# A first layer normalisation in place in four buffers, with the means and variances of the first eight quads made by ScalarE instead of VectorE

### Which function is being tuned?

```python
def _layernorm(x, axis=-1, eps=1e-05):
    m = jnp.mean(x, axis=axis, keepdims=True)
    v = jnp.var(x, axis=axis, keepdims=True)
    return (x - m) / jnp.sqrt(v + eps)

def reference(x, src, dst, ...):
    edge_index = jnp.stack([src, dst])
    h = jnp.maximum(_layernorm(x, axis=-1), 0.0)
    x = x + _L0_gnn_ref(h, edge_index, ...)     # 3 layers: mean over edges, two products, bias, layernorm, relu, residual
    h = jnp.maximum(_layernorm(x, axis=-1), 0.0)
    x = x + _L1_gnn_ref(h, ..., src, dst)       # 3 layers: mean over edges, two products, bias, relu
    return x
```

### Which lines change?

The rows are normalised in place, in X, XR, G and OUT in turn, so that there are four buffers where there were two pairs; a buffer is loaded again when its own quad has been stored, and the store of the next quad is issued before that wait. For quads 0 to 7 ScalarE makes the negative mean (a Copy with scale -1/D and an accumulated output) and the sum of the squared differences (a Square with the negative mean as bias), four passes each for a quad, with the passes of the next quad ahead of the normalisation of this one; VectorE makes only the reciprocal and the product. From quad 8 on VectorE makes the moments as before. The loop with the permutation steps covers quads 8 to 15, and quads 16 to 19 follow without them, as before. Hunks that only give the waits on a_stored four buffers are left out.

```diff
@@ -62,6 +62,9 @@
         N_CONSTS = 12
         A_COUNT = 2
         A_MID = A_COUNT + 2
+        ROWS = 4
+        GROUPS = NQ // ROWS
+        assert NQ % ROWS == 0 and 2 * A_COUNT == ROWS and 2 * A_MID == 2 * ROWS
         STEPS = EC // (2 * A_COUNT * CB)
         assert EC == 2 * A_COUNT * CB * STEPS and NQ == 4 + 4 * (NQ // 2 - A_MID - 2)
         diff_i = sb("diff_i", [P, P], I32)
...
@@ -179,8 +182,8 @@
         put_r = flat_y[:, 0:4 * EK].rearrange("p (c t) -> p c t", t=4)
         ub = flat_y[:, 4 * EK:4 * EK + 7 * NT].rearrange("p (k c) -> p k c", k=7)
         cnt_pb = flat_y[:, 4 * EK + 7 * NT:4 * EK + 8 * NT]
-        row_in = [X[:, :, :, :].rearrange("p q c k -> p q (c k)"), XR[:, :, :]]
-        row_out = [G[:, :, :], OUT[:, :, :]]
+        sums = sb("sums", [P, 2, 2, QUAD], F32)
+        rows_in_place = [X[:, :, :, :].rearrange("p q c k -> p q (c k)"), XR[:, :, :], G[:, :, :], OUT[:, :, :]]
         T = sb("T", [P, 2, D], F32)
         next_w = T[0:EP, :, :].rearrange("p a d -> p (a d)")[:, 0:EC * K].rearrange("p (c k) -> p c k", k=K)
         gstage = sb("gstage", [P, QUAD], I32)
...
@@ -252,13 +255,15 @@
         w_high = sem("w_high")
         w_low = sem("w_low")
         quads_ready = sem("quads_ready")
-        a_loaded = [sem(f"a_loaded{b}") for b in range(2)]
+        a_loaded = [sem(f"a_loaded{b}") for b in range(ROWS)]
         a_stats = sem("a_stats")
         a_link = sem("a_link")
+        a_link2 = sem("a_link2")
+        a_summed = sem("a_summed")
         a_std = sem("a_std")
         a_norm = sem("a_norm")
         a_out = sem("a_out")
-        a_stored = [sem(f"a_stored{b}") for b in range(2)]
+        a_stored = [sem(f"a_stored{b}") for b in range(ROWS)]
         x_staged = sem("x_staged")
         y_staged = sem("y_staged")
         y_loaded = [sem(f"y_loaded{j}") for j in range(QUAD)]
...
@@ -425,17 +430,17 @@
         @block.sync
         def _(sp):
             def load_rows(b, row):
-                sp.dma_start(row_in[b], x[ds(row, QUAD * P), :].rearrange("(p c) d -> p c d", c=QUAD)).then_inc(a_loaded[b], 16)
+                sp.dma_start(rows_in_place[b], x[ds(row, QUAD * P), :].rearrange("(p c) d -> p c d", c=QUAD)).then_inc(a_loaded[b], 16)
 
             def store_rows(s, b, row):
                 wait_alone(sp, a_out, QUAD * (s + 1))
-                sp.dma_start(H[0][ds(row, QUAD * P), :].rearrange("(p c) d -> p c d", c=QUAD), row_out[b]).then_inc(a_stored[b], 16)
+                sp.dma_start(H[0][ds(row, QUAD * P), :].rearrange("(p c) d -> p c d", c=QUAD), rows_in_place[b]).then_inc(a_stored[b], 16)
 
             sp.wait_ge(pads_set, 2)
             for ends, wide in ((src, src_w), (dst, dst_w)):
                 sp.dma_start(wide[0:EP - 1, :], bass.AP(ends.tensor, 0, [[EC, EP - 1], [1, EC + K]])).then_inc(edges_loaded, 16)
                 sp.dma_start(wide[EP - 1:EP, 0:EC], bass.AP(ends.tensor, (EP - 1) * EC, [[EC, 1], [1, EC]])).then_inc(edges_loaded, 16)
-            for b in range(2):
+            for b in range(ROWS):
                 load_rows(b, QUAD * P * b)
             def load_weights(l, part=None):
                 wa, wb = (W_l[l], W_r[l]) if l < LA else (Ws_neigh[l - LA], Ws_self[l - LA])
...
@@ -461,18 +466,24 @@
                     sp.dma_start(H[l][TOP - P:TOP, :].rearrange("p (a d) -> p a d", a=2),
                                  zeros[:, 0:D // 2].unsqueeze(1).broadcast_to([P, 2, D // 2])).then_inc(zero_rows, 16)
 
-            with sp.Fori(0, NQ // 2 - 2) as i:
-                for b in range(2):
-                    s = 2 * i + b
-                    store_rows(s, b, QUAD * P * s)
-                    load_rows(b, QUAD * P * (s + 2))
-            for s in range(NQ - 4, NQ - 2):
-                store_rows(s, s % 2, QUAD * P * s)
-                load_rows(s % 2, QUAD * P * (s + 2) if s + 2 < NQ - 1 else N - QUAD * P)
-            store_rows(NQ - 2, 0, QUAD * P * (NQ - 2))
-
-            sp.wait_ge(a_stored[0], 16 * (NQ // 2))
-            store_rows(NQ - 1, 1, N - QUAD * P)
+            store_rows(0, 0, 0)
+
+            def store_and_load(g):
+
+                for b in range(ROWS):
+                    s = ROWS * g + b + 1
+                    store_rows(s, (b + 1) % ROWS, QUAD * P * s)
+                    wait_alone(sp, a_stored[b], 16 * g + 16)
+                    load_rows(b, QUAD * P * (s + ROWS - 1) if not isinstance(g, int) or b < ROWS - 1 else N - QUAD * P)
+
+            with sp.Fori(0, GROUPS - 2) as g:
+                store_and_load(g)
+            store_and_load(GROUPS - 2)
+            for s in range(NQ - ROWS + 1, NQ - 1):
+                store_rows(s, s % ROWS, QUAD * P * s)
+
+            sp.wait_ge(a_stored[(NQ - 2) % ROWS], 16 * GROUPS)
+            store_rows(NQ - 1, ROWS - 1, N - QUAD * P)
 
             def load_tile(l, q, j):
 
...
@@ -1257,29 +1268,44 @@
                 last = nc.scalar.copy(next_w[:, :, k], src_w[:, k:k + EC])
             last.then_inc(next_built, 1)
 
-            def normalise(i, b, free):
-
-                s = 2 * i + b
-                act.wait_ge(a_stats, s + 1)
-                nc.scalar.activation(ms[:, b, 0, :], mv[:, b, :, 1], ACT.Sqrt, bias=eps[:, 0:1]).then_inc(a_std, 1)
+            def normalise(g, b):
+
+                s, two = ROWS * (g if isinstance(g, int) else g + 2) + b, b % 2
+                if not isinstance(g, int):
+                    act.wait_ge(a_stats, ROWS * g + b + 1)
+                    nc.scalar.activation(ms[:, two, 0, :], mv[:, two, :, 1], ACT.Sqrt,
+                                         bias=eps[:, 0:1]).then_inc(a_std, 1)
                 act.wait_ge(a_norm, s + 1)
-                if free:
-
-                    act.wait_ge(a_stored[b], 16 * i)
                 for j in range(QUAD):
-                    nc.scalar.activation(row_out[b][:, j, :], row_in[b][:, j, :], ACT.Relu, bias=ms[:, b, 2, j:j + 1],
-                                         scale=ms[:, b, 1, j:j + 1]).then_inc(a_out, 1)
-
-
-            for b in range(2):
-                normalise(0, b, False)
-            with act.Fori(1, A_MID) as i:
-                for b in range(2):
-                    normalise(i, b, True)
+                    nc.scalar.activation(rows_in_place[b][:, j, :], rows_in_place[b][:, j, :], ACT.Relu,
+                                         bias=ms[:, two, 2, j:j + 1], scale=ms[:, two, 1, j:j + 1]).then_inc(a_out, 1)
+
+
+            spare = [work[:, k, :] for k in range(5)] + [V[:, :], XG[:, 0, :], XG[:, 1, :]]
+
+            def sum_rows(g, b):
+
+                s, two = ROWS * g + b, b % 2
+                act.wait_ge(a_loaded[b], 16 * g + 16)
+                for k, (func, scale, bias) in enumerate(((ACT.Copy, -1.0 / D, None), (ACT.Square, 1.0, 0))):
+                    for j in range(QUAD):
+                        shifted = {} if bias is None else {"bias": sums[:, two, bias, j:j + 1]}
+                        nc.scalar.activation(spare[QUAD * k + j], rows_in_place[b][:, j, :], func, scale=scale,
+                                             accum_out=sums[:, two, k, j:j + 1], **shifted).then_inc(a_summed, 1)
+                    act.wait_ge(a_summed, QUAD * (2 * s + k + 1))
+                nc.scalar.activation(ms[:, two, 0, :], sums[:, two, 1, :], ACT.Sqrt, bias=eps[:, 0:1],
+                                     scale=1.0 / D).then_inc(a_std, 1)
+
+            act.wait_ge(consts_made, N_CONSTS)
+            sum_rows(0, 0)
+            for s in range(2 * ROWS):
+                if s + 1 < 2 * ROWS:
+                    sum_rows((s + 1) // ROWS, (s + 1) % ROWS)
+                normalise(s // ROWS, s % ROWS)
             split_weights()
-            with act.Fori(A_MID, NQ // 2) as i:
-                for b in range(2):
-                    normalise(i, b, True)
+            with act.Fori(0, GROUPS - 2) as k:
+                for b in range(ROWS):
+                    normalise(k, b)
 
             act.wait_ge(quads_ready, 1)
             qh, nh = first_heavy(act)
...
@@ -1472,33 +1498,41 @@
                 v.tensor_tensor(oh_b[:, b, :, 1, :], oh_b[:, b, :, 0, :], bc_in(self_b[:, cols], NT),
                                 ALU.mult).then_inc(cnt_built, 1)
 
-            def moments(i, b):
-                s = 2 * i + b
-                if not isinstance(i, int) or i > 0:
+            def moments(k, b):
+                s, two = ROWS * (k + 2) + b, b % 2
+                dve.wait_ge(a_out, QUAD * (s - 1))
+                dve.wait_ge(a_loaded[b], 16 * (k + 2) + 16)
+                for j in range(QUAD):
+                    v.bn_stats(mvb[:, two, j, :], rows_in_place[b][:, j, :]).then_inc(a_link, 1)
+                wait_alone(dve, a_link, (QUAD + 1) * (ROWS * k + b) + QUAD)
+                for j in range(QUAD):
+                    last = v.bn_aggr(mv[:, two, j, :], mvb[:, two, j, :])
+                last.then_inc(a_stats, 1)
+
+            def scales(k, b):
+                s, two = ROWS * (k + 2) + b, b % 2
+                dve.wait_ge(a_std, s + 1)
```

(76 more changed lines are left out.)

### What does the profiler show before the change?

How to read it: one execution, slowest core, us unless ns; L and a number is a source line. 1 busy time by engine, 2 the same in 40 slices (tenths; PEclk the granted TensorE clock), 3 DMA queues, 4 the chain that set the end, 5 groups by cost and what they waited for, 6 DMA issues and landing times.

```text
span 2480.3 us, 48340 instructions
## 1 busy us (share of the span) xinstructions
PE 2247.6 (91%) x10954; PEld 1825.5 (74%) x10955; DVE 1643.3 (66%) x3191; ACT 1187.7 (48%) x2555; POOL 943.8 (38%) x1081
## 2 busy tenths in 40 slices
PE   2245999998999998988999899999999999999998
PEld 1244777787887887656888788888788888877786
DVE  8875997777998777978777544444444445665454
ACT  2344565455665555989777533333333334112222
POOL 0573745554553221675644400211401110563333
PEclk9956999999999999999999999999999999999999
DMA  7475664453855443999888854544745453896553
GB/s 251 171 272 175 191 187 132 123 155 107 230 157 153 125 148 104 261 287 277 211 204 228 211 178 162 151 125 139 217 161 161 123 147 124 266 295 191 165 164 106
DMA packets 211643, 448.59 MB, mean 181 GB/s; under 512 B 29359, under 2 KB 32231, under 8 KB 206450
## 3 DMA queue, kind: packets, MB, share of 16 engines
q1 hardware_dynamic: 152674, 308.18, 36.7%
q0 software_dynamic: 58896, 139.64, 25.2%
HBM read 279.54 MB, written 168.66 MB: 181 GB/s over the span
## 4 chain that ended last, share of the span: by engine, by line
PE 66%; DVE 12%; issue 8%; DMA 5%; ACT 5%; POOL 1%; SPq 1%; DVEq 1%; POOLq 0%; ACTq 0%
PE bank L1162 19%; PE bank L1164 19%; PE bank L1163 19%; PE bank L1128 6%; PE bank L1154 3%; DVE work L1842 2%; DMA X<-h 2%; DVE work L1847 2%; DVE work L1885 1%; DMA X<-in_x 1%; DVE xlo L1829 1%; DVE mvb L1481 1%; ACT work L1342 1%; ACT work L1331 1%; DMA XR<-in_x 1%
## 5 line engine op out<-in xcount | busy, mean ns | idle before, releaser
L1300 ACT CAST xhi<-bank 128x512 fp32r<-128x512 f32 x474 | 278.1, 587 | 656.3 <-PE bank L1128 646.2
L1885 DVE TENSOR_TENSOR work<-bank,bias 128x512 f32<-128x512 f32 x474 | 327.0, 690 | 373.8 <-PE bank L1164 366.3
L740 POOL DMA_INDIRECT G<-h,stage_i x192 | 209.4, 1091 | 682.2 <-DVE V L1944 614.6
L1829 DVE TENSOR_TENSOR xlo<-bank,xhi 128x512 fp32r<-128x512 f32 x474 | 325.5, 687 | 173.7 <-ACT xhi L1300 173.3
L1162 PE MATMUL bank<-W,xhi 128*128 128x512 f32 x948 | 400.5, 422 | 11.8 <-DVE xlo L1829 11.6
L1164 PE MATMUL bank<-W,xlo 128*128 128x512 f32 x948 | 379.3, 400 | 0.0
L1163 PE MATMUL bank<-W,xhi 128*128 128x512 f32 x948 | 378.8, 400 | 0.0
L1128 PE MATMUL bank<-ident,X 128*128 128x128 f32 x1896 | 288.0, 275 | 38.0 <-DMA X<-h 15.9
L1128 PEld LDWEIGHTS bank<-ident,X 128*128 128x128 f32 x1896 | 233.2, 141 | 117.0 <-issue 43.7
L1372 ACT CAST vhi<-bank 128x512 fp32r<-128x512 f32 x186 | 109.2, 587 | 406.6 <-PE bank L1154 406.6
L1162 PE MATMUL bank<-wspare,xhi 128*128 128x512 f32 x632 | 262.8, 416 | 6.9 <-DVE xlo L1829 6.9
(11 more groups left out here) (296 smaller groups left out, 4581.7 us busy)
## 6 DMA issues: line engine op xcount, KB each, us to landing
h<-OUT SPq DMA_DIRECT2D x395, 256.0 KB, 3.5
X<-h SPq DMA_DIRECT2D x395, 256.0 KB, 3.0
x<-Y SPq DMA_DIRECT2D x79, 256.0 KB, 5.6
XR<-x SPq DMA_DIRECT2D x79, 256.0 KB, 2.8
X<-in_x SPq DMA_DIRECT2D x10, 1024.0 KB
XR<-in_x SPq DMA_DIRECT2D x10, 1024.0 KB, 7.2
h<-G SPq DMA_DIRECT2D x10, 1024.0 KB, 4.9
h<-OUT SPq DMA_DIRECT2D x10, 1024.0 KB, 4.9
```

What stands on the lines that cost most here:

```text
L740: pool.indirect_dma_start(out=G[:, j, :], out_offset=None, in_=H[l], in_offset=bass.IndirectOffsetOnAxis(ap=stage_i[:, j:j + 1], axis=0)). ...
L1300: nc.scalar.copy(xhi[:, b, :, :].rearrange("p c k -> p (c k)"), psT[b][:, :]).then_inc(xhi_ready, count(q, j))
L1829: v.tensor_tensor(xlo[:, b, :, :].rearrange("p c k -> p (c k)"), psT[b][:, :], xhi[:, b, :, :].bitcast(F32).rearrange("p c k -> p (c k)"), ...
L1885: v.tensor_tensor(HB[:, b, :], psH[b][:, :], bias[:, l, :], ALU.add).then_inc(hb_ready, count(q, j))
```

### How fast was the old version?

| | us |
|---|---|
| Median of three runs | 2482.89 (2479.77 to 2485.2) |
| The profiled execution, its own time | 2482.01 |
| Span of the profile | 2480.3 |
| TensorE busy (PE) | 2247.6 (91%) |
| VectorE busy (DVE) | 1643.3 (66%) |
| ScalarE busy (ACT) | 1187.7 (48%) |
| GpSimd busy (POOL) | 943.8 (38%) |
| Granted TensorE clock, mean | 0.966 |

### Did it help?

Change in run time: -0.93%.

| | before | after |
|---|---|---|
| Median, us | 2482.89 (2479.77 to 2485.2) | 2458.81 (2457.48 to 2462.72) |
| Ratio, 95% interval | | 0.9907 (0.9893 to 0.992) |
| Span of the profile, us | 2480.3 | 2455.7 |
| TensorE busy, us | 2247.6 | 2243.0 |
| VectorE busy, us | 1643.3 | 1621.1 |

The account below looks back on a forecast made before the run. The prediction took two chains ahead of the layers as the bound, VectorE's ending at about 180 us instead of 211 and GpSimd's at about 183; both give 30 us with nothing behind changed: 2453 us, range 2440 to 2467.

Parts of the forecast that it names:

- VectorE reaches the weights at 83 us instead of 99.6 and the loop at 102 instead of 118.6: VectorE before the layers: losing bn_stats and aggregates, about 23 us for eight quads, and one 3 us load wait.
- 9 us for a quad: ScalarE, quads 0 to 7: 6.1 us for statistics with roots plus 2.93 for normalisation, against about 10 of VectorE's counting.
- ScalarE would hold VectorE only after quad 5: Before the weights: ScalarE is hidden until quad 5, then holds VectorE; quad 7 has its root at about 77 us.
- GpSimd's chain: From first_i to the table store: starts at 61 us instead of 80.32, needs 122 us again, ends at about 183.
- the loop: VectorE, quads 8 to 19: 25.7 us of load waits mostly go, transfers stay about 6.1 us a quad; end about 180.
- both chains: Ahead of the layers: VectorE's ends at about 180 instead of 211, GpSimd's at about 183; both give 30 us.
- The feared late loads: ScalarE's passes with loads late behind four loads, weights and stores: 20 us a quad instead of 9.
- the slower case: VectorE reaches the loop 60 us later than forecast, kernel about 2500 us; chance of slower 0.02.
- nothing behind the start of the layers changes: Layers after the first 214 us: no change there, so the 30 us gained ahead of them stays.

### Why was the prediction right, and which terms were off?

**The main cause of the 24 us.** The layers start behind two chains: the positions of the nodes, at the end of VectorE's, and the store of the node table, at the end of GpSimd's, which starts when VectorE has made first_i and issues 80 gathers. The first tile gather does not read the node table; it stands behind it in GpSimd's program, and no run tried another order. The change shortens VectorE's chain by 35.2 us (positions at 175.86 instead of 211.02) and moves GpSimd's by 13.3 us (table stored at 188.47 instead of 201.78). Before, VectorE's chain set the start; after, GpSimd's does. The first matmul of the layers therefore moves by 25.1 us, from 220.07 to 194.99, and the time by 24.1, from 2482.89 to 2458.81. In all seven kernels measured the first matmul came 9.0 to 9.1 us after the positions or 6.5 to 6.6 us after the table store, whichever was later. Delays showed the same: six more passes on GpSimd (11.3 us) cost 11 us of the time, and 10.7 us more work on VectorE ahead of the positions cost 1.5 us, which the timing cannot tell from none.

**Both parts are needed, and the buffers come first.** With the four buffers alone the kernel took 2469.1 us, 15.6 less than before. They moved the positions by 23.2 us but first_i by only 3.5. ScalarE's statistics added on top bring about 9 us more: they moved first_i by another 12.4 us and the first matmul by another 11.7. With ScalarE's statistics alone, in the same order but with the two pairs of buffers, the kernel took 2518.4 us, 1.3% more than before, since ScalarE stood idle 16.16 us for the load of the third quad and 7.5 to 7.8 us for each of the next five. Another order of ScalarE's work with two pairs was not tried.

**The prediction said that VectorE reaches the weights at 83 us instead of 99.6 and the loop at 102 instead of 118.6.** Measured: 84.28 and 103.33. It took ScalarE at 9 us for a quad; it was 8.6. It said that ScalarE would hold VectorE only after quad 5, with quad 7's root at 77. The root came at 77.96, with VectorE waiting 6.24 us for it, but there was a hold for quad 5 already. ScalarE had stood idle 4.48 us for the load of quad 4, and 5.35 to 7.42 us in the three other kernels that do the same work up to there. Quad 0 was normalised at 24.2 us, but its store was issued at 32.75, behind the transfers of weights and constants in SyncE's order, and the load of quad 4 into the same buffer followed at 41.01, when the store had landed (timelines of SyncE, ScalarE and VectorE, changed kernel).

```profile
32.75 0.52 SPq L437 DMA_DIRECT2D h<-X  x1
...
41.01 0.37 SPq L433 DMA_DIRECT2D X<-in_x  x1
```

```profile
46.73 0.63 ACT L1293 ACTIVATE work<-X 128x512 f32<-128x512 f32 x1 [4.48 <-DMA X<-in_x]
```

```profile
15.73 0.18 DVE L1526 RECIPROCAL ms<-ms 128x4 f32<-128x4 f32 x1 [1.16 <-ACT ms L1296]
...
55.30 0.24 DVE L1558 COPY Y<-bank 128x80 f32<-128x80 f32 x1 [1.69 <-PE bank L1065]
...
61.23 0.18 DVE L1526 RECIPROCAL ms<-ms 128x4 f32<-128x4 f32 x1 [2.09 <-issue]
...
78.34 0.18 DVE L1526 RECIPROCAL ms<-ms 128x4 f32<-128x4 f32 x1 [6.24 <-ACT ms L1296]
```

**The mis-sized term: GpSimd's chain.** The prediction had it start at 61 us, last 122 us and end at 183, and took that as the start of the layers' first gather, 30 us earlier than before. Measured: start 64.45, table store 124.0 us later at 188.47, first gather 3.1 us after that, at 191.57. That is 8.6 us later than forecast, but the error of the time is only 6 us, by a term that the prediction did not have: the first matmul came 3.4 us after the first gather, where it had come 6.2 us after it while VectorE's sequencer held it. That these 2.8 us went the other way is luck.

The start was late because work that leaves an engine uncovers waits behind it. Ahead of first_i VectorE lost the statistics of six quads (six times 2.92, 17.5 us) and a wait of 3.3 us for a load, 20.8 us in all. It got new waits of 1.16 us and 2.09 us for ScalarE and of 1.69 us for TensorE's counts (the first three rows above; the one that says issue ends with ScalarE's root for quad 5, 60.85 to 61.15), 4.9 us. What is left is the 15.9 us by which first_i moved, from 79.83 to 63.96. The waits also cover each other: with VectorE's wait for ScalarE's root for quad 5 moved behind first_i, a wait of 1.45 us for TensorE appeared, and first_i came 1.8 us earlier against the root instead of the 2.4 that were expected. How late the root comes also differs between executions: first_i came at 63.96, 65.27 and 65.71 in three kernels that are the same up to there.

The chain itself grew by 2.6 us: the 80 gathers were busy 92.8 us instead of 89.1, and the wait for the last of them was 1.1 us shorter. Most take 0.94 to 0.96 us. Counted gather by gather, the time above 0.945 us stands almost all in gathers that overlap one of VectorE's tensor_tensors of 0.4 us or more, with both inputs in SBUF: 12.9 us of 13.5 in the kernel before, 16.7 of 17.2 in the changed one. These tensor_tensors work on the weights and the permutation, and in the changed kernel they follow each other more closely, so that 34 gathers overlap one instead of 31. This is read from where the records stand in the traces (the last section has the rows); no run took the tensor_tensors away. The Trainium skill (GPSIMD Engine Reference, Key points) names GpSimd as the only engine for indirect gathers; in every kernel run here all 80 are on it. From the first of them to the table store it took 121.5 to 128.9 us (the six added passes left out), so the chain moves with first_i and did not get shorter in any variant.

**The other term that was off: the loop.** The prediction put the positions at about 180, because it let the transfers, at 6.1 us a quad, set the pace of all twelve quads. They came at 175.86. From the loop's start to the positions it is 72.5 us where it was 92.4. Eight quads ran at VectorE's own 6.03 us with no wait for a load, the last four at 3.7 to 5.6 us, since enough loads had been issued ahead. The window from 120 to 160 us shows the DMA engines nearly always busy, 349 GB/s at a DMA share of 0.98, against 292 GB/s at 0.85 in the window of 160 to 200 us of the kernel before (columns: window, length, busy time and count of TensorE, its weight loads, VectorE, ScalarE and GpSimd, granted clock, DMA share, GB/s):

```profile
120.00:160.00 40.00, 22.29 (x96) 21.00 (x96) 37.08 (x104) 23.45 (x37) 31.18 (x29) 0.50 0.98 349
```

This saved 4 us against the prediction, and none of it could reach the end, since the other chain was later by then.

**In sum.** The forecast named both chains and had them nearly equal, at 180 and 183. They were 12.6 us apart in their last steps (175.86 and 188.47), 10 us counted to the first matmul, and the later one carried the error: a gain of 24 us instead of 30. The feared late loads did occur, 4.5 us for one quad, and not for every quad as the slower case needed; they do occur for every quad from the third on when the four buffers are missing. That nothing behind the start of the layers changes held: the first matmul came 25.1 us earlier, and the span is 24.6 us shorter.

**Moving work to the idle engine.** The Trainium skill (Perfetto Trace Analysis, Optimizing Scalar/DVE Operations) says that offloading some work to ScalarE may make sense when VectorE is saturated. The trace agrees with the four buffers in place: VectorE, 70 to 90% busy in the first three slices before, lost 22 us of busy time, ScalarE got 43, and the kernel gained about 9 us on top of the buffers. With the two pairs of buffers the same move cost 1.3%.

### What carries over to other kernels?

When two chains meet at a gate, read from the trace how far each is from it, each with its own last steps (here 9.0 us behind one and 6.5 us behind the other): a change is worth what the later of the two new ends gives, here 25 us out of 35. Work taken from an in-order engine uncovers waits that it hid, so that 20.8 us taken away gave 15.9. And before work that reads a buffer is moved to an engine that also frees this buffer, count the buffers: with two, each load fell between that engine's steps, and a gain became a loss.

### What did the runs show of the hardware?

- An accumulating pass of ScalarE over 128x512 (0.61 us as a copy, 0.71 as a square with a bias from memory) comes with a read-out instruction of 0.19 us that mostly overlaps the next pass: the passes started 0.61 and 0.70 us apart. Eight of them, the root and the waits for the sums took about 5.7 us for a quad, where VectorE's statistics took 2.92.
- A tensor_tensor of VectorE with both inputs in SBUF holds back GpSimd's indirect gathers, as far as their places in the traces show it. In the seven kernels 21 of the 560 gathers took 1.98 us or more, and each of them ended 0.81 to 0.83 us after the end of a tensor_tensor that it overlapped. In each kernel one of 6.40 to 6.41 us started 13.5 us after VectorE began to sum the weights, and one of 3.2 us started 8.6 to 8.7 us after it, whether they were the 22nd and 24th of the 80, the 24th and 26th, or the 34th and 36th, and wherever the stage lay in time (84 to 134 us). In the changed kernel (timelines of GpSimd and VectorE) the first gather ends at 96.17, 0.82 us after VectorE's end at 95.35, and the second at 104.24, 0.82 us after 103.42, the end of a series of tensor_tensors that began at 98.11:

```profile
92.97 3.20 POOL L604 DMA_INDIRECT wspare_full<-next_tab,first_i  x1 [0.30 <-issue]
...
97.83 6.41 POOL L604 DMA_INDIRECT wspare_full<-next_tab,first_i  x1 [0.30 <-issue]
```

```profile
94.66 0.69 DVE L1689 TENSOR_TENSOR W<-V,W 128x512 fp32r<-128x512 f32 x1
...
102.93 0.49 DVE L1704 TENSOR_TENSOR wspare_full<-wspare_full,nid 128x320 f32<-128x320 f32 x1
```

  None of the 335 gathers without such a tensor_tensor beside them took more than 1.22 us, and none of the 135 of these beside a bn_stats more than 0.95. The Trainium skill (SBUF — State Buffer, SBUF: two separate sides) says that an operation of VectorE with two inputs in SBUF and one of GpSimd that reads SBUF cannot hold the port pair that the two engines share at the same time, and that the second waits for the first to finish. The trace agrees, and it shows a gather waiting for a whole series of such operations, not for one. No run took VectorE's work away beside the gathers.
- The highest rate of the transfers in this stage was 349 GB/s, at a DMA share of 0.98, in the window of 120 to 160 us of the changed kernel, where loads and stores of 1 MB run beside each other and beside GpSimd's gathers. VectorE's only waits for loads from there to the positions, two of 1.8 us, came at the end of this window and behind it. The Trainium skill (DMA: Bandwidth & Descriptors, Bandwidth) gives 341 GB/s for single loads of 1 MB issued from GpSimd; the trace's rate for the mixture is close to it.
